# Decoder kernel: the routed layer split into two tiles and laid into the layers around it

**Profile.** One profiled execution on the slowest core, in us unless ns is written; L12 is line 12 of the kernel. 1 busy time (PEld: TensorE's weight loads), 2 busy tenths in 40 slices (PEclk: granted clock), 3 DMA queues, 4 the chain that ended last, 5 costly groups with the idle time before them and its releaser, 6 DMA issues. The chain is left out here.

```text
span 723.0 us, 19000 instructions
## 1 busy us (share of the span) xinstructions
PE 576.0 (80%) x7226; PEld 462.7 (64%) x7246; DVE 494.0 (68%) x1168; ACT 386.1 (53%) x806; POOL 293.5 (41%) x497
## 2 busy tenths in 40 slices
PE   1689889999997582647999999999995588998750
PEld 1467677777665471436878888888874366777640
DVE  5458887778885377547676777777773367887427
ACT  1478766556653020135766666667562456766523
POOL 1315566545433231012454454555554334453215
PEclk9999999999999596769999999999998569999985
DMA  4356654232110000000000000000000322211001
GB/s 133 96 160 176 177 142 94 50 82 54 46 39 2 1 0 0 0 12 8 5 5 8 4 4 7 4 4 4 1 1 1 87 52 69 67 46 40 1 1 59
DMA packets 43515, 31.50 MB, mean 44 GB/s; under 512 B 2992, under 2 KB 41648, under 8 KB 42800
## 3 DMA queue, kind: packets, MB, share of 16 engines
q1 hardware_dynamic: 43008, 30.18, 16.0%
q10 hardware_dynamic: 432, 0.29, 0.2%
HBM read 9.49 MB, written 1.05 MB: 15 GB/s over the span
## 5 line engine op out<-in xcount | busy, mean ns | idle before, releaser
L732 DVE TENSOR_REDUCE mx<-banks 128x8 f32<-128x1024 f32 x96 | 117.4, 1223 | 64.7 <-PE banks L419 64.4
L1558 POOL TENSOR_TENSOR P<-P,rinv 128x1024 f32<-128x1024 f32 x32 | 60.7, 1897 | 87.5 <-DVE rinv L1507 87.5
L1370 PE MATMUL banks<-xT,loaded_last 128*128 128x128 f32 x512 | 68.7, 286 | 0.4 <-ACT xT L1482 0.4
L1370 PEld LDWEIGHTS banks<-xT,loaded_last 128*128 128x128 f32 x512 | 63.4, 199 | 2.5 <-ACT xT L1482 0.7
L613 ACT ACTIVATE P<-banks 128x1024 f32<-128x1024 f32 x48 | 49.5, 1031 | 24.1 <-PE banks L437 24.0
L613 ACT ACTIVATE PT<-banks 128x1024 f32<-128x1024 f32 x48 | 49.3, 1028 | 23.7 <-PE banks L437 23.4
L838 POOL TENSOR_TENSOR ve<-mv,eps 128x1 f32<-128x1 f32 x48 | 9.2, 191 | 122.4 <-DVE mv L785 122.4
L1447 ACT ACTIVATE QW<-banks,d_qbs,d_qs 128x128 f32<-128x128 f32 x128 | 48.1, 460 | 18.2 <-PE banks L1370 18.2
L437 PE MATMUL banks<-big,minus 64*128 64x128 bf16 x768 | 56.4, 224 | 0.0
L1503 DVE TENSOR_REDUCE rsum<-P 128x8 f32<-128x1024 f32 x32 | 39.0, 1220 | 21.9 <-ACT P L1434 21.9
L1439 ACT ACTIVATE PT<-banks 128x1024 f32<-128x1024 f32 x32 | 32.8, 1025 | 37.0 <-PE banks L1351 37.0
(11 more groups left out here) (318 smaller groups left out, 1574.7 us busy)
## 6 DMA issues: line engine op xcount, KB each, us to landing
KW<-big SPq DMA_DIRECT2D x102, 128.0 KB, 2.6
VW<-big SPq DMA_DIRECT2D x42, 128.0 KB, 2.6
loaded_last<-in_last_dram SPq DMA_DIRECT2D x2, 768.0 KB, 5.0
loaded_late<-in_late_dram SPq DMA_DIRECT2D x1, 1026.0 KB, 5.5
loaded_late<-in_late_dram SPq DMA_DIRECT2D x1, 1025.5 KB, 5.7
ctx<-in_ctxT_dram SPq DMA_DIRECT2D x1, 1024.0 KB, 5.0
QW<-in_repeat_dram SPq DMA_DIRECT2D x1, 1024.0 KB, 5.7
kmask<-in_mask_BxS_ik_dram SPq DMA_DIRECT2D x1, 1024.0 KB, 5.4
```

Source lines behind the costliest of these rows:

```text
L732: nc.vector.tensor_reduce(sb["mx16"][:, :, 4 * g:4 * g + 4], S_ps.rearrange("p j (e k) -> p j e k", k=S), op=ALU.max, axis=AX.X).then_inc( ...
L1370: last = nc.tensor.matmul(bank[:, e * S:(e + 1) * S], weight[:, pair * 128:(pair + 1) * 128], sb["xT"][:, q, :], start=True, stop=True)
L1558: nc.gpsimd.tensor_tensor(sb["P"][:, u, :, :], sb["P"][:, u, :, :], bc(sb["rinv"][:, u, :], 2, S), ALU.mult).then_inc(p_ready, 1)
```

**Starting point.**

| what | us |
|---|---|
| median of 3 runs | 724.78 (722.57 to 724.79) |
| the profiled execution's own time | 724.82 |
| its span, first to last instruction | 723.0 |
| TensorE busy | 576.0 (80%) |
| VectorE busy | 494.0 (68%) |
| ScalarE busy | 386.1 (53%) |
| GpSimd busy | 293.5 (41%) |
| mean granted TensorE clock | 0.920 |

**Computes.**

```python
x = _layernorm(x + _L0_attn_ref(x, ...))        # 16 heads of 8
x = _layernorm(x + _L0_xattn_ref(x, ctx, ...))  # 16 heads of 8, causal, rotary
x = _layernorm(x + _L0_ffn_ref(x, ...))         # routed layer
x = _layernorm(x + _L1_attn_ref(x, ...))        # 16 heads of 64 ("wide")
x = _layernorm(x + _L1_xattn_ref(x, ctx, ...))  # 16 heads of 8, key mask
x = _layernorm(x + _L1_ffn_ref(x, ...))         # recurrence over the batches

def _L0_ffn_ref(x, ...):
    weights = (x @ router_w)[..., 0] + router_b[0]
    k = int(CAP * s)                            # 16 of 128 tokens
    topv, topi = jax.lax.top_k(weights, k)
    sel_mask = (weights > topv[:, -1][:, None])
    kc = k - 1                                  # 15 tokens are processed
    sel_idx = jnp.sort(topi[:, :kc], axis=1)
    x_sel = x[bidx, sel_idx]
    hn = rmsnorm(x_sel, ln1)
    q = rope(heads(hn @ wq), pos_sel); kk = rope(heads(hn @ wk), pos_sel); v = heads(hn @ wv)
    a = softmax(q kk^T / sqrt(hd) + m_sel)
    x1 = x_sel + (a v) @ wo
    x2 = x1 + gelu(rmsnorm(x1, ln2) @ w1) @ w2
    out = zeros_like(x).at[bidx, sel_idx].set(x2 * w_sel[..., None])
    return out + x * (1.0 - sel_mask)[..., None]
```

**Change tried.** The routed layer becomes a class whose methods emit one named step of one tile on one engine. A tile is 128 rows, that is eight batches. Tile 0's steps up to its projected attention and first sum go into the slots N to N+7 of the drain (N is 32, the number of batch passes of the two small-head steps together); on TensorE they stand in the slot ahead of its later waits for VectorE and ScalarE. Tile 0's remaining steps stand between the two layers, interleaved with tile 1's early steps. Tile 1's late steps stand in slots 0 to 8 of the wide layer, mostly one step of an engine in each. Small-head layer, routed layer and wide layer share one block, so no barrier stands between them. The wide layer's hardware loop is replaced by slots written out, and X is turned from where it lies, without the DMA to `xs`.

Each method below is called with (engine, tile, step, parts). Instructions have the same operations as before on half as many rows of the tile axis; the wait and signal semaphores are one set for each tile.

```diff
@@ small-head layer, TensorE, slot(t) @@
-                    if has(i):
+                if has(i) and not (routes and t == N):
                         shifted_scores(i, g)
 ...
                     if has(y):
                         nc.tensor.matmul(Y_ps, sb["ONT"][:], stage(y)["o"][:], start=True, stop=True).then_inc(out_done, 1)
+                if routes and t == N:
+                    pe.wait_ge(chosen_ready, B // 2)
+                    layer.tensor(pe, 0, "gather")
+                    shifted_scores(i, 0)
 ...
+            if routes and t == N + 1:
+                layer.tensor(pe, 0, "mask")
+            if routes and t == N + 2:
+                layer.tensor(pe, 0, "keys", 0, 1)
+            if routes and t == N + 3:
+                layer.tensor(pe, 0, "keys", 2, 3)
+            if routes and t == N + 4:
+                layer.tensor(pe, 0, "values", 0, 1)
+            if routes and t == N + 5:
+                layer.tensor(pe, 0, "values", 2, 3)
+                layer.tensor(pe, 0, "biases")
+            if routes and t == N + 6:
+                layer.tensor(pe, 0, "attended")
+            if routes and t == N + 7:
+                layer.tensor(pe, 0, "projected")
                 if routed(t - 9):
                     pe.wait_ge(chosen_ready, t - 9 - (N - B) + 1)
                 if has(o):
 ...
                     values(o)
+            if routes and t == N:
+                causal_mask(i, 1, T_ps, "causal_t", exp_ready)
+                shifted_scores(i, 1)
@@ small-head layer, VectorE, end of slot(t) @@
+            if routes and t == N:
+                layer.vector(dve, 0, "gather")
+            if routes and t == N + 1:
+                layer.vector(dve, 0, "rotate")
+            if routes and t == N + 2:
+                layer.vector(dve, 0, "keys", 0, 1)
+            if routes and t == N + 3:
+                layer.vector(dve, 0, "keys", 2, 3)
+                layer.vector(dve, 0, "shifted")
+            if routes and t == N + 4:
+                layer.vector(dve, 0, "sums")
+                layer.vector(dve, 0, "values", 0, 1)
+            if routes and t == N + 5:
+                layer.vector(dve, 0, "values", 2, 3)
+                layer.vector(dve, 0, "attended")
+            if routes and t == N + 7:
+                layer.vector(dve, 0, "first sum")
@@ class RoutedLayer, tensor(), the parts of keys and values @@
+                js = self.PARTS[part]
                     for j in range(js.start, js.stop):
+                    last = nc.tensor.matmul((a, b)[part % 2][:, (j - js.start) * D:(j - js.start + 1) * D],
+                                            self.repeat[:, j, :], source, start=True, stop=True)
@@ wide layer, TensorE @@
-            pe.wait_ge(late_loaded, 16 * LATE_LOADS)
+        layer.tensor(pe, 0, "normed")
+        layer.tensor(pe, 1, "gather")
+        layer.tensor(pe, 0, "hidden")
+        layer.tensor(pe, 1, "mask")
+        layer.tensor(pe, 1, "keys", 0, 1)
+        layer.tensor(pe, 0, "second")
+        layer.tensor(pe, 1, "keys", 2)
+        layer.tensor(pe, 0, "scatter", 0, 1)
+        layer.tensor(pe, 1, "keys", 3)
 ...
+            if i == -1:
+                layer.tensor(pe, 1, "values", 0, 1)
                 if has(n):
                     pe.wait_ge(xt_ready, n + 1)
                     project(sb["d_q"], n, q, 0, bank_a, q_done)
+            if i == 0:
+                layer.tensor(pe, 1, "projected")
+            if i == 1:
+                layer.tensor(pe, 1, "hidden")
 ...
+                layer.late_bank_free(pe, i)
                     project(sb["d_k"], n, q, 0, bank_c, k_done)
 ...
-                    pe.wait_ge(x_loaded[p], (half + 2) * 16)
+                layer.normalised(pe, b)
 ...
-                    nc.tensor.transpose(bank_a[:, 0:S], xs[:, p, :], sb["ident"][:]).then_inc(xt_done, 1)
+                nc.tensor.transpose(bank_a[:, 0:S], X[:, b, :], sb["ident"][:]).then_inc(xt_done, 1)
                 if has(r):
                     values(r, 1, q)
-            slots(pe, slot)
+            if i == -1:
+                layer.tensor(pe, 1, "attended")
+            if i in (0, 3, 4, 5):
+                pe.wait_ge(v_ready, 2 * i + 2)
+            if i == 0:
+                layer.tensor(pe, 1, "normed")
+            if i == 3:
+                layer.tensor(pe, 1, "second")
+            if i == 4:
+                layer.tensor(pe, 1, "scatter", 0)
+            if i == 5:
+                layer.tensor(pe, 1, "scatter", 1)
+        for i in range(-LEAD, B + LAG):
+            slot(i)
@@ wide layer, VectorE @@
+        layer.vector(dve, 0, "normed")
+        layer.vector(dve, 1, "gather")
+        layer.vector(dve, 1, "rotate")
+        layer.vector(dve, 0, "gate")
+        layer.vector(dve, 1, "keys", 0)
+        layer.vector(dve, 0, "gated")
+        layer.vector(dve, 1, "keys", 1)
+        layer.vector(dve, 0, "second sum")
+        layer.vector(dve, 0, "spread")
+        layer.vector(dve, 1, "keys", 2)
+        layer.vector(dve, 0, "sum of 0")
+        layer.vector(dve, 0, "moments of 0")
+        layer.vector(dve, 0, "sum of 1")
+        layer.vector(dve, 0, "shift")
+        layer.vector(dve, 0, "moments of 1")
+        layer.vector(dve, 1, "keys", 3)
+        layer.vector(dve, 1, "shifted")
+        layer.vector(dve, 0, "normalise")
+        layer.vector(dve, 1, "sums")
+        layer.vector(dve, 1, "values", 0, 1, 2, 3)
 ...
                 if has(i):
                     inverse_sums(i, 0)
+            if i == 0:
+                layer.vector(dve, 1, "first sum")
+            if i == 2:
+                layer.vector(dve, 1, "gate")
+            if i == 3:
+                layer.vector(dve, 1, "gated")
+            if i == 4:
+                layer.vector(dve, 1, "second sum")
+                layer.vector(dve, 1, "spread")
+            if i == 5:
+                layer.vector(dve, 1, "sum of 0")
+                layer.vector(dve, 1, "moments of 0")
+            if i == 6:
+                layer.vector(dve, 1, "sum of 1")
+                layer.vector(dve, 1, "shift")
+            if i == 7:
+                layer.vector(dve, 1, "moments of 1")
+            if i == 8:
+                layer.vector(dve, 1, "normalise")
@@ decoder() @@
-        small_head_attention(nc, "layer0", banks, sb, X, [self0, cross0], later_loads=later_loads, late_loaded=late_loaded)
-        routed_ffn(nc, banks, sb, X, late_loaded)
-        wide_head_attention(nc, ps, sb, X, xs, late_loaded)
+        layer = RoutedLayer(nc, ctx, banks, sb, X)
         own = sb["QW"][:].rearrange("p u h k -> p (u h) k")
-        small_head_attention(nc, "layer1", banks, sb, X, [cross1], own)
+        with ExitStack() as early, nc.Block() as block:
+            small_head_attention(nc, block, early, "layer0", banks, sb, X, [self0, cross0], later_loads=later_loads,
+                                 late_loaded=late_loaded, layer=layer)
+            wide_head_attention(nc, block, early, ps, sb, X, layer)
+        with ExitStack() as later, nc.Block() as block:
+            small_head_attention(nc, block, later, "layer1", banks, sb, X, [cross1], own)
         recurrence_output(nc, banks[:, 0, :], sb, X, own, out)
```

More of the change, by code:

```diff
@@ L50, in after @@
     eng.wait_ge(sem, count)
[L53 to L74, removed]
 FIRST = [
@@ new lines, in small_head_attention, with has, routed, ranked @@
+    slots_of = range(-8, N + (8 if routes else 7))
+    def has(b):
+        return 0 <= b < N
+    def routed(b):
+        return routes and N - B <= b < N
+    def ranked(t):
+        return sum(min(max(t - 6 - (N - B) + 1 - k, 0), B) for k in range(3))
+    @block.sync
+    def _(sp):
+        def stack(b, terms):
+            for t in terms:
+                q_part, k_part = TERMS[t]
+                sp.dma_start(terms_of[b // 2 % 3][t:128:HD, :, :, :],
+                             parts[:, b // 2 % 2, q_part:3 + k_part + 1:3 + k_part - q_part, :])\
+                    .then_inc(stacked[b // 2 % 3], 16)
+        def slot(t):
+            b = t + 2
+            if has(b) and t % 2 == 0:
+                sp.wait_ge(low_ready, b // 2 + 1)
+                stack(b, range(4, 6))
+            b = t + 4
+            if has(b) and t % 2 == 0:
+                sp.wait_ge(rows_zeroed, 3)
+                after(sp, t_done, 2 * (b - 4))
+                sp.wait_ge(high_ready, b // 2 + 1)
+                stack(b, range(0, 1))
+            b = t + 3
+            if has(b) and t % 2:
+                sp.wait_ge(middle_ready, b // 2 + 1)
+                stack(b, range(1, 4))
+            if later_loads and t % 2 == 0 and 0 <= t < 2 * len(later_loads):
+                dst, src, loaded = later_loads[t // 2]
+                sp.dma_start(dst, src).then_inc(loaded, 16)
+        for t in slots_of:
+            slot(t)
@@ new lines, in slot @@
+                    values_projected(t + 2)
+                if has(t + 6) and roped(t + 6):
+                    queries_and_keys(t + 6)
```

(241 more changed lines are left out.)

1938 lines of the change are left out of this document (877 added, 1061 removed), and 7 rows, old and new, of the table vector.

**Effect.** Faster: a run takes 3.3% less time than it did.

| what | before | after |
|---|---|---|
| median time, us | 724.78 | 702.62 (700.31 to 703.83) |
| span of the profiled execution, us | 723.0 | 700.3 |
| mean granted TensorE clock | 0.920 | 0.942 |

The medians differ by 22.2 us, where 28.8 us were forecast. The ratio of the changed kernel to the kernel before is 0.9673, 95% interval 0.96 to 0.9746. It goes by the means of four runs each, and the fourth run of the kernel before took 732.18 us, so it stands for 24 us and not 22.

What follows compares the result with a forecast made beforehand. The prediction took a chain, not one engine, to bound the kernel where the change acts. 724.8 - 39 saved ahead of the wide layer's first maximum + 10 given back in the wide layer = 696 us, range 686 to 709.

Steps and rivals of the forecast that it cites:

- The main cause: Drain to first wide maximum: tile 0 fills VectorE's waits of 2 to 2.4 us per drain slot; tiles' middle halves overlap.
- the 39 us that the stretch was to lose: Drain's start to first wide maximum: about 65 us in place of 104, DMA of X and barriers among the saving.
- how full VectorE runs in the stretch: Same stretch: 52 us of VectorE work, busy eight tenths of the time as chained slots still wait, so about 65 us.
- What the wide layer gives back: Wide layer: second tile's late steps in its slots cost together about 10 us.
- TensorE's added products: Wide layer, TensorE busy 194 of 200 us: second tile's late products, about 4.5 us, are added in full.
- VectorE's 9 us of work in front of the sums: Wide slots: VectorE work ahead of sums and maxima costs another 4 to 6 us, though VectorE has waits there.
- The way to a slower kernel: Nine wide slots stall TensorE fully, drain slots grow to 8 us, giving back 40 us: 729 us; slower 0.03.

**Why the prediction was nearly right.**

**The main cause, as forecast.** The routed layer's chain was taken out of the way by overlap. Between the drain's last turned maxima and the wide layer's first maximum the time fell from 104.96 to 72.83 us, while VectorE's work there stayed near (58.7 and 54.8 us). Tile 0's early half filled VectorE's waits in the drain, and tile 1's late half went into the wide layer's slots. Each of the two overlaps is shown by itself: with tile 0's steps put behind the drain again the kernel took 720.61 us, 18 us more than the changed one by the ratios, and with tile 1's late half put ahead of the wide slots 721.99 us, 20 us more, each known to within 6 us. Either one taken away leaves the kernel only 6 or 4 us faster than the kernel before. So half an overlap is worth little here: the late chain of one tile with half the rows took 24.6 us by itself, where that of both tiles together had taken 31.5 us.

**Barrier, DMA and loop counted for little.** The prediction put barriers and DMA inside the 39 us that the stretch was to lose, without a sum for each, and the loop nowhere. With one of the two barriers back, between the small-head and the wide layer, the kernel took 704.26 us, 1.2 us more by the ratios and within the intervals, and the stretch 73.0 us against 72.8. With only loop and DMA taken out of the kernel before, it took 726.11 us, ratio 0.9983 (0.9955 to 1.0012). The wide layer's first maximum came 2.7 us sooner behind the last normalised batch there, and no more than that can be put down to them.

**The step that was mis-sized: how full VectorE runs in the stretch.** The prediction took 52 us of VectorE work at eight tenths busy, 65 us, so 39 us saved. It measured 54.8 us of work in 72.83 us, or three quarters busy, and 32.1 us saved. Of the 7.8 us that the stretch was longer than forecast, 2.8 are more work and 5.0 more waiting (18.0 us in place of 13). The changed kernel's VectorE at its three longest waits, and the products of TensorE that stood ahead of the third:

```profile
229.27 0.29 DVE L769 TENSOR_TENSOR Y<-banks,XB 128x128 f32<-128x128 f32 x1 [3.45 <-PE banks L539]
...
262.56 0.22 DVE L1170 TENSOR_TENSOR cs_prod<-banks,loaded_constants 128x64 f32<-128x64 f32 x1 [3.45 <-PE banks L1005]
...
284.10 2.84 PE L1412 MATMUL banks<-xT,loaded_last 128*128 128x128 f32 x24
...
287.87 1.23 DVE L1170 TENSOR_TENSOR KW<-banks,att 128x512 f32<-128x512 f32 x2 [2.37 <-PE banks L1026]
```

The first wait, in the drain, is mostly not new. In the kernel before the same one lasted 2.91 us, and with tile 0's steps behind the drain 2.65 us:

```profile
228.61 0.29 DVE L757 TENSOR_TENSOR Y<-banks,XB 128x128 f32<-128x128 f32 x1 [2.91 <-PE banks L560]
```

```profile
227.82 0.29 DVE L750 TENSOR_TENSOR Y<-banks,XB 128x128 f32<-128x128 f32 x1 [2.65 <-PE banks L539]
```

The second is in the handover between the two layers: TensorE does the second tile's gathering products from 259.44 us on, the one that VectorE needs is the last of them, and VectorE's own stream has nothing else that is ready. The third wait comes from the order on TensorE: the second tile's last value products stand behind three groups of the wide layer's projections (24 of them, 2.84 us). No run took one of these waits away. Of the 2.8 us of added work 1.6 are an operation of 128x128 that took 1.91 us beside a GpSimd operation of 1.89 us; with GpSimd made to start behind it, it took 0.28 us and the stretch 71.75 us.

**What the wide layer gives back: forecast 10 us, measured 11.3.** With the late steps out of the wide slots the layer took 211.8 us, the same as before within 1.2 us, so it is the late steps and not the written-out slots. The prediction's split into TensorE's added products (4.5 us) and VectorE's 9 us of work in front of the sums (4 to 6 us) came out in part, so that its sum came so near is partly luck. The added products took 4.6 us. But TensorE's busy time grew by 7.7 us (202.2 to 209.9): the other 3.1 us are the wide layer's own products that ran slower, as its first 7.4 us had a granted clock of 0.60, where they had 1.00 in the kernel before. The changed kernel, and below it the kernel before:

```profile
292.58:300.00 7.42, 4.84 (x27) 4.16 (x27) 4.11 (x6) 1.89 (x4) 1.90 (x1) 0.60 0.01 2
```

```profile
326.31:333.73 7.42, 5.00 (x49) 4.72 (x49) 6.19 (x7) 3.56 (x9) 1.90 (x1) 1.00 0.03 9
```

VectorE's busy time grew by 17.2 us: about 10 us are the moved steps, near the 9 that were forecast, and 7.2 are operations that stretched beside GpSimd, as the spread from 1.23 to 2.86 us. With the late steps of seven slots put ahead of the slot's first sums, VectorE's busy time fell by these 7.2 us and the layer by 2.8 us, to 219.1. So what VectorE is shown to cost there is its being held up, a term that the forecast didn't have. That the other 8 us are TensorE's is argued from its busy time, 209.4 of 219.1 us against 202.2 of 210.6 in the kernel before, and no run removed the products alone.

**The way to a slower kernel didn't come.** The prediction named drain slots of 8 us and stalls of TensorE in the wide slots, and 729 us; its own 40 us given back lead to 736 us from the forecast of 696, and not to 729. The slot of the drain with the gathering grew to 7.3 us (from 5.0), the next two took 4.9 and 4.6 us, and the wide layer gave back 11.3 us.

**The granted clock rose as well**, from 0.76 to 0.88 over the stretch up to the wide layer's first maximum, and TensorE's busy time there fell from 59.7 to 50.3 us. TensorE was busy 57% of that stretch before and 69% after. It was not tested by itself: up to 9.4 of the 32.1 us can be these faster products, which overlap with VectorE's fewer waits. With tile 0 behind the drain the clock was back at 0.76 and the busy time at 60.1 us, so the 18 us of that run hold the same share. The Trainium skill, "Perfetto Trace Analysis", section "Optimization Strategy", says that interleaving stages whose most-contended engine differs may help; this case's runs agree, with 18 and 20 us for the two places.

**What to carry to other kernels.**

Between two pipelines look for a chain whose engines all wait, cut it into tiles, and lay one tile into the drain ahead and the other into the slots behind; count on the chain's waits, not on its busy time, and expect most of the gain only when both ends are overlapped. A tile of half the rows took 24.6 of the 31.5 us of the late chain here, so splitting without any overlap should gain nothing; that is argued, as no run did it. When steps are laid into a full slot, put those of VectorE that read two SBUF tensors where GpSimd is idle, and let GpSimd's own long operations that nobody waits for start behind VectorE's short ones that somebody does.

**What the runs showed of the hardware.**

A VectorE operation can last as long as the GpSimd operation beside it. The 128x128 multiplication by a column, SBUF to SBUF, took 1.91 us when GpSimd's 1.89 us operation had begun 0.06 us ahead, and 0.28 us when GpSimd began behind it. Two multiplications of 128x256 with two SBUF inputs took 2.41 us beside GpSimd's 1.97 us and 0.76 us at 266.90 us in the same trace, and a spread of 128x1024 took 2.86 us beside GpSimd's 1.90 us and 1.23 us without.

The Trainium skill, "SBUF — State Buffer", section "Who interferes with whom", says that VectorE and GpSimd share a port pair that is locked for a whole instruction, taken by a VectorE instruction in a two-port mode or with two SBUF inputs against a GpSimd instruction that reads SBUF. The traces agree for two SBUF inputs, with 2.41 against 0.76 us and 2.86 against 1.23 us. The multiplication by a column has one SBUF tensor as input and was held up as well, 1.91 against 0.28 us; whether it ran in a two-port mode no row shows. By the same section a tensor reduction does not take part; no run here was made to test that.
